# Picking two experts on one plus the exponential instead of on its reciprocal

### Which function is being tuned?

```python
x = x + tanh(g_xattn) * xattn(ctx, layernorm(x))        # 16 heads, softmax, Wfc
xf = layernorm(x).reshape(-1, 128)                       # 4096 tokens
gates = sigmoid(xf @ Wg)                                 # 8 routed experts
vals, idx = top_k(gates, 2)
vals = vals / vals.sum(axis=-1, keepdims=True)
w = zeros((T, 8)).at[arange(T)[:, None], idx].add(vals)
shared = silu(xf @ Ws1) * (xf @ Ws3) @ Ws2
h = silu(einsum('td,edf->tef', xf, We1)) * einsum('td,edf->tef', xf, We3)
routed = einsum('tef,efd,te->td', h, We2, w)
x = x + tanh(g_ffn) * (shared + routed) / 3
```

### What was edited?

The reciprocal leaves the picks. One plus the exponential is bounded at 1e38 in the same instruction, the reductions that looked for the largest gate look for the smallest sum, and the first pick is put out of the way by adding 2e38 instead of by subtracting 4. `pick` writes the first expert's rank straight into the last column of `c_sb`, and the small instruction that made 9 - rank of it is left out; the comparison in `low_rows` uses the rank instead, which takes one new instruction in `slot_table` (`slot_late`). `shares` takes the reciprocals of the two chosen sums, over 32 tiles at once.

```diff
-                def pick(scores, top, picked):
+                def pick(scores, top, which, picked):
                     then(dve.tensor_tensor(key, scores, spread(top), ALU.is_equal))
                     then(dve.tensor_tensor(key, key, late, ALU.mult))
-                    then(dve.tensor_reduce(rank[:, tiles], key, AX_X, ALU.max))
-                    then(dve.tensor_tensor(picked, key, spread(rank[:, tiles]), ALU.is_equal))
+                    then(dve.tensor_reduce(which, key, AX_X, ALU.max))
+                    then(dve.tensor_tensor(picked, key, spread(which), ALU.is_equal))
...
                     dve.wait_ge(gate_exp, g + 1)
-                    then(dve.tensor_scalar(gt, gt, 1.0, None, ALU.add))
-                    then(dve.reciprocal(gt, gt))
-                    then(dve.tensor_reduce(top1[:, tiles], gt, AX_X, ALU.max))
+                    then(dve.tensor_scalar(gt, gt, 1.0, LARGEST, ALU.add, ALU.min))
+                    then(dve.tensor_reduce(top1[:, tiles], gt, AX_X, ALU.min))
                 if part == 1:
-                    pick(gt, top1[:, tiles], pick1)
+                    pick(gt, top1[:, tiles], c_sb[:, tiles, D + 1], pick1)
                 if part == 2:
-                    dve.tensor_scalar(c_sb[:, tiles, D + 1], rank[:, tiles], -1.0, float(E + 1), ALU.mult, ALU.add)
-                    then(dve.scalar_tensor_tensor(out=gt2, in0=pick1, scalar=-4.0, in1=gt, op0=ALU.mult, op1=ALU.add))
-                    then(dve.tensor_reduce(top2[:, tiles], gt2, AX_X, ALU.max))
+                    then(dve.scalar_tensor_tensor(out=gt2, in0=pick1, scalar=2.0 * LARGEST, in1=gt, op0=ALU.mult,
+                                                  op1=ALU.add))
+                    then(dve.tensor_reduce(top2[:, tiles], gt2, AX_X, ALU.min))
                 if part == 3:
-                    pick(gt2, top2[:, tiles], pick2)
+                    pick(gt2, top2[:, tiles], rank[:, tiles], pick2)
...
             def shares():
 
+                dve.reciprocal(top1[:, :], top1[:, :])
+                then(dve.reciprocal(top2[:, :], top2[:, :]))
                 then(dve.tensor_tensor(share[:, :], top1[:, :], top2[:, :], ALU.add))
...
+                then(dve.tensor_scalar(slot_late[:, :], slot_e[:, :], -1.0, float(E + 1), ALU.mult, ALU.add))
                 then(dve.tensor_tensor(slot_at[:, :], slot_at[:, :], slot_c[:, :], ALU.subtract))
...
-                                         scalar=float(s + 1) if s < E else slot_e[:, s - E:s - E + 1],
+                                         scalar=float(E - s) if s < E else slot_late[:, s - E:s - E + 1],
```

More of the change, by code:

```diff
@@ L58, in gated_attention_and_experts @@
     NOWHERE = 1000.0
+    LARGEST = 1e38
     ZROWS = 8
@@ L164, in gated_attention_and_experts @@
         slot_c = sb("slot_c", [P, DYN])
+        slot_late = sb("slot_late", [P, DYN])
         slot_at = sb("slot_at", [P, DYN])
```

### What did one profiled run look like?

The page is one execution under the profiler, slowest core; times in us unless marked ns, Lnnn a source line. Parts: engine busy times, 40 slices in busy tenths (PEclk is TensorE's granted clock), DMA queues, the critical chain, the costliest instruction groups (busy, mean ns, idle before and its releaser), DMA issues.

```text
span 446.2 us, 10643 instructions
## 1 busy us (share of the span) xinstructions
PE 354.7 (79%) x3712; PEld 266.4 (60%) x3712; DVE 341.5 (77%) x846; ACT 262.1 (59%) x598; POOL 279.3 (63%) x375
## 2 busy tenths in 40 slices
PE   0699999997998969899649943999999999999400
PEld 0366677675766638576537832777777777778200
DVE  2569999999999999999839831677776666667357
ACT  1257888886677846687524621556666555556244
POOL 4364666664579966888587771037777777777700
PEclk9999999999899988999958995999999999999955
DMA  3930699991011110000011714123336666631189
GB/s 103 282 88 3 256 394 388 399 391 35 25 32 45 37 49 25 27 27 25 26 38 48 267 54 132 49 71 96 90 117 230 232 229 228 237 145 49 51 276 294
DMA packets 39331, 62.36 MB, mean 140 GB/s; under 512 B 5936, under 2 KB 23344, under 8 KB 39280
## 3 DMA queue, kind: packets, MB, share of 16 engines
q1 hardware_dynamic: 32704, 51.12, 33.4%
q0 software_dynamic: 4992, 10.30, 6.9%
q10 hardware_dynamic: 1584, 0.27, 0.3%
HBM read 18.32 MB, written 31.56 MB: 112 GB/s over the span
## 4 chain that ended last, share of the span: by engine, by line
PE 39%; DVE 17%; issue 15%; POOL 14%; ACT 8%; DMA 5%; SPq 1%; DVEq 0%; POOLq 0%; ACTq 0%
POOL expert_rows L544 8%; PE ps L1221 6%; PE ps L1164 5%; PE ps L1223 5%; PE ps L1222 5%; POOL token_sums L624 3%; PE ps L1258 3%; DVE row_max L941 3%; PE ps L1118 3%; PE ps L1153 2%; DVE inv_sum L982 2%; PE ps L1183 2%; PE ps L1174 2%; ACT xT_hi L748 2%; PE ps L1200 1%
## 5 line engine op out<-in xcount | busy, mean ns | idle before, releaser
L624 POOL DMA_INDIRECT token_sums<-prob,y_at x92 | 94.3, 1025 | 60.2 <-DVE prob L1041 38.2
L544 POOL DMA_INDIRECT expert_rows<-c_sb,pos x64 | 63.9, 999 | 17.0 <-issue 17.0
L743 ACT ACTIVATE h_hi<-prob 128x512 fp32r<-128x512 f32 x62 | 38.3, 631 | 35.1 <-DVE prob L1004 35.1
L736 ACT ACTIVATE probT<-ps 128x512 f32<-128x512 f32 x62 | 37.0, 598 | 31.1 <-PE ps L1223 25.2
L586 POOL TENSOR_TENSOR k_mask<-k_st,head_mask 128x512 f32<-128x512 f32 x32 | 33.5, 1046 | 32.3 <-ACT k_st L699 32.0
L1118 PE MATMUL ps<-k_mask,qT 32*64 32x256 f32 x512 | 45.1, 424 | 8.5 <-DVE prob L947 7.8
L1004 DVE TENSOR_TENSOR prob<-ps,probT 128x512 f32<-128x512 f32 x62 | 40.5, 685 | 9.5 <-ACT probT L736 5.3
L941 DVE TENSOR_REDUCE row_max<-ps 128x16 f32<-128x1024 f32 x32 | 39.0, 1219 | 8.4 <-PE ps L1118 8.3
L1025 DVE TENSOR_TENSOR xT_lo<-ps,xT_hi 128x512 fp32r<-128x512 f32 x23 | 15.9, 692 | 35.9 <-ACT xT_hi L748 35.9
L1009 DVE TENSOR_TENSOR h_lo<-prob,h_hi 128x512 fp32r<-128x512 f32 x62 | 40.7, 689 | 3.1
L707 ACT ACTIVATE probT<-ps 128x512 f32<-128x512 f32 x64 | 35.1, 595 | 9.8 <-PE ps L1164 9.7
(11 more groups left out here) (164 smaller groups left out, 937.3 us busy)
## 6 DMA issues: line engine op xcount, KB each, us to landing
expert_rows<-zeros SPq DMA_DIRECT2D x36, 520.0 KB, 5.5
c_sb<-expert_rows SPq DMA_DIRECT2D x23, 260.0 KB, 2.7
wbuf_hi<-w_hi SPq DMA_DIRECT2D x15, 384.0 KB, 3.2
wbuf_lo<-w_lo SPq DMA_DIRECT2D x15, 384.0 KB, 3.7
w_raw<-in_L_ffn_We_dram SPq DMA_DIRECT2D x24, 128.0 KB, 4.1
c_sb<-token_sums SPq DMA_DIRECT2D x8, 256.0 KB, 5.1
xT_lo<-token_sums SPq DMA_DIRECT2D x8, 256.0 KB, 5.7
out_dram<-x_sb SPq DMA_DIRECT2D x8, 256.0 KB, 5.0
```

The lines of the kernel that those rows point to most:

```text
L544: pool.indirect_dma_start(out=xs, out_offset=bass.IndirectOffsetOnAxis(pos[:, k, i:i + 1], 0), in_=c_sb[:, i, :], in_offset=None).then_inc ...
L624: pool.indirect_dma_start(out=ys, out_offset=bass.IndirectOffsetOnAxis(y_at[:, s, k:k + 1], 0), in_=yrows[:, s % 2, k * D:(k + 1) * D], in ...
```

### What were the times without the change?

| | |
|---|---|
| Median of three runs | 450.26 us |
| The profiled execution | 447.97 us |
| Its span, first to last instruction | 446.2 us |
| VectorE (DVE) busy | 341.5 us, 77% |
| TensorE (PE) busy | 354.7 us, 79% |
| GpSimd (POOL) busy | 279.3 us, 63% |
| ScalarE (ACT) busy | 262.1 us, 59% |
| Mean granted TensorE clock | 0.931 of full speed |

### Faster or slower?

The edit saved 0.72% of the run time.

The changed kernel takes 446.59 us (median of 20 runs, 444.0 to 449.25), the kernel before 450.05 in the same series (20 runs). The ratio is 0.9928 [0.9909, 0.9947], that is 3.2 us less, between 2.4 and 4.1. The prediction was 447.0, and its sum 3.2 us.

The account below looks back on a forecast made before the run. VectorE was taken to bound the attention loop, then GpSimd's scatters, then TensorE. Terms 0.6 + 2.2 + 0.66 - 0.27 = 3.2 us, subtracted from the 450.26 median: 447.1, rounded to 447.0; range 445.4 to 449.2.

Parts of the forecast that it names:

- Group 0: Step 15: hold moves from L825 to the equality L827, next row maximum L941 starts 0.6 us earlier.
- Group 1: Step 23: picks escape k_mask, 2.7 us saved there, part lost to a hold in step 24; 2.2 us taken.
- the upper branch of the text: Group 1's high end: if TensorE's idle and the L904 hold two steps later also go, up to 3.8 us saved.
- TensorE's idle time and clock in step 24: Before its scores at 164.18, TensorE idles 1.6 us instead of 4.27, with its clock kept.
- Group 2: Step 31: no k_mask comes, picks run unheld, full 0.66 us saved and passed on to GpSimd's start at 222.86.
- Group 3: Behind attention: its 0.66 us is worth nothing, since GpSimd's back-to-back scatters cover it.
- The shares: Two reciprocals over 128x32 ahead of row split L1025: 0.67 less 0.40 idle, costing 0.27 us (0.14 to 0.38).
- The rank's copy: Reduction writing the c_sb column that L841 wrote: taken as costing nothing, 0.05 us a group as upper end.
- the hold stays in group 1: Rival: L842 is held until k_mask ends in step 23; only 1.75 us gained in all, 448.5 us; chance 0.3.
- GpSimd swallows groups 0 and 1: Rival: GpSimd is the real bound up to step 24; only 0.4 us is left, 449.9 us; chance 0.15.
- New holds: Rival: picks of step 24 and a later normalisation fall under k_mask; 0.9 us slower, 451.2 us; chance 0.05.
- three signs of being wrong: VectorE idle in steps 15 to 24; holds only moving onto normalisations of steps 24 to 26; GpSimd's start at 222.86 unmoved.

Follow-up runs that it names:

- group 0 late: Changed kernel with group 0's picks moved behind the subtraction (L951) and the shares worked out in unit 3; 445.48 us, ratio 0.9907 to the kernel before.

### Why the prediction held, point by point

The total was right: 3.2 us forecast, 3.2 measured (2.4 to 4.1). That reciprocals taken out ahead of a hold are worth several times their length was forecast, with its place, and the reciprocal put back in group 1 shows it. That the two numbers agree so closely is luck: the forecast's largest term is a middle between two outcomes, and no run of the 20 lies between 446.15 and 447.03, where the median falls. The terms:

- **Group 0, 0.6.** Measured 0.58 to 0.61 in all three profiles of after (9.09 us to 8.48 to 8.51), with the hold moved to the equality as said. What the equality did not gain by escaping (0.77 in the text) is in fact to be had: with the hold of step 16 beside it, it makes the 1.43 us that steps 15 to 17 lose in the kernel with group 0 late (21.48 to 20.05).
- **Group 1, 2.2 between 0.7 and 3.8.** The mechanism was right: no pick over 0.3 us in step 23, 2.60 us saved there where 2.7 was the sum, and 1.9 to 3.8 us of time lost when 0.58 us is put back. The middle value was no outcome that a profile shows: steps 23 to 27 end either 3.0 to 3.1 us ahead of the first profile of before, or not at all (the second profile of before is 0.44 longer), and the median of many runs falls between. The prediction named the place of the returning hold rightly (the last picks of step 24, at 163.89 and 163.97) and its size as 0.8 to 1.6: it measured 0.83 on the scan and 1.35 on the equality over what they take without a hold. What lies behind step 24 makes the rest. Where the scan was held, step 24 grew by 0.83 us, and steps 25 to 27 fell by 1.35, from 19.32 to 17.97, nearly all of it in step 26 (7.74 to 6.37), whose two normalisations before had taken 1.37 and 1.15 us and here took 0.54 and 0.57. That is the upper branch of the text ("if these go too"). Where the equality was held, step 24 grew by 1.85 and steps 25 to 27 by 0.78. So the term was mis-sized: 3.1 or nothing, where 2.2 stood.
- **TensorE's idle time and clock in step 24.** Forecast: 1.6 us instead of 4.27, with its clock kept. In the second and third profiles the idle is 1.65 us, but the granted clock fell there all the same (0.50 from 161.89 to 166.01). In the first profile the idle before these scores is 0.12 and the clock had fallen a step earlier. The step that failed is "with its clock kept"; the gain did not come from there. By the traces it is rather where the clock fell in step 24 that the copy of the keys came late enough for the equality.
- **Group 2, 0.66.** Measured 0.57 to 0.59 (7.05 to 6.48, 6.47, 6.46). The removed pieces are 0.66; some 0.07 goes to a pick that stands 0.32 ahead of the next where it was 0.25. TensorE's wait fell from 1.81 to 1.22 (the row at 212.10), and GpSimd's start from 222.86 to 221.22, so it passed on as said.
- **Group 3, nothing.** The scatters set TensorE's start in both; its wait for rows grew from 11.55 to 12.32 us, and its start moved by 1.23 us with the last scatter (268.43 to 267.23). Its 0.66 us shows nowhere.
- **The shares, 0.27.** 0.12 measured, just under the lower end of 0.14. The term was mis-sized on both sides: the reciprocals delay the instruction behind them by 0.60 us (282.75 to 283.35) and not 0.67, and 0.48 of it was covered, where the idle of 0.40 was taken for the whole cover.
- **The rank's copy, nothing measurable.** The kernel with that alone stands at 0.9997 [0.9967, 1.0028].

The rivals: "the hold stays in group 1" was not seen in any of the three profiles. The reciprocal put back brings a hold back, on the equality and not on L842 as that rival had it: 449.4 and 449.8, about a microsecond more than the 448.5 worked out. In the trace of its second run 0.94 us of gain are left from step 14 to step 31 (113.16 to 112.22), about what groups 0 and 2 give; the rival's 0.75 for group 1 is not among them, since step 23 takes 10.78 us where it took 10.84. "GpSimd swallows groups 0 and 1" falls with the same runs. "New holds" came true in part: a hold in step 24 is there in all three profiles of after, but only in one did it, with those behind it, take back group 1's gain, and nothing came out slower. So of the prediction's three signs of being wrong, holds that only move behind the picks, one is half fulfilled in that one profile; VectorE shows no idle time in steps 15 to 24, and GpSimd's start behind attention did move. Whether the two halves of the 20 runs are these two patterns is argued from three profiles (447.81 us with the larger hold; 445.53 and 445.97 with the smaller), and not shown for each run; the 448.38 us of the run with reciprocals in groups 0 and 2 that kept the gain speaks against a clean division.

The Trainium skill ("SBUF — State Buffer", section "SBUF: two separate sides") gives the shared pair to whichever starts first, for its whole instruction. The runs agree that one side is blocked while the other works, but not by recorded starts: equalities recorded 0.42 to 0.44 us ahead of k_mask were held in seven profiles, and one recorded 0.43 us ahead was free. The measurement decides.

### What carries over to other kernels?

Where one engine holds another up, price an edit by where each instruction then stands against the other engine's long ones, and not by its length: 0.58 us in one place was worth two to four microseconds, and two of them elsewhere about one in the trace and less in the times. A term with such a margin has two outcomes and no middle, so give both their chance, and profile the kernel several times before a step is explained: the first profile here showed a gain that had vanished, the next two the whole of it. Look then for placements that stand clear of the other engine altogether, as the picks of group 0 did behind the subtraction.

### What did the runs show of the hardware that was not expected?

- A hold can begin before the other engine's recorded start, and the distance alone does not say when. The equality was held for 1.82 and 1.58 us when it was recorded 0.42 us (the reciprocal in group 1 put back) and 0.44 us (after, step 24) ahead of k_mask; there the copy of the keys had ended and k_mask followed a scatter without a wait. It was free at 0.43 us (group 0 late, step 24) and at 0.05 us (after, step 16), where the copy had not ended.
- Not only the comparisons are held: the scan took 1.12 us instead of 0.29, a normalisation with one large input 1.37 instead of 0.33.
- The same kernel's granted clock differs between executions in one place, 0.72 against 1.00 in step 23, with the work before it alike; it costs L1168 0.88 us there.
- After waiting some 12 us for rows, the same kernel's TensorE takes 7.57 us from the first turn to the third at a granted clock of 0.59 in one profile, and 8.69 at 0.50 in the next, with a wait of 12.32 us in both. A microsecond of spread between executions comes from there.
